# Two transformer layers on eight cores: short stages share blocks, two experts' weights split earlier

### What does this kernel compute?

```python
x = _layernorm(x + _L0_attn_ref(x, ...))      # causal, 16 heads of 8, 1024 tokens per sequence
x = _layernorm(x + _L0_ffn_ref(x, ...))
x = _layernorm(x + _L1_attn_ref(x, ...))      # causal, 16 heads of 64 over 256 rows
x = _layernorm(x + _L1_ffn_ref(x, ...))

# _L0_ffn_ref: a second attention, a projection, then 8 experts with top 2
attn = jax.nn.softmax(scores, axis=-1)
ao = jnp.einsum('bhst,bhtv->bhsv', attn, V)
mla_out = ao @ o_w + o_b
probs = jax.nn.softmax(mla_out @ router_w + router_b, axis=-1)
topw, topi = jax.lax.top_k(probs, TOPK)
h1 = jax.nn.gelu(einsum(mla_out, w1) + b1); h2 = einsum(h1, w2) + b2
return hs + 0.3 * jnp.einsum('bse,ebsd->bsd', combine, h2)

# _L1_ffn_ref: 14 experts with top 2
result = jnp.clip(x + moe_out, -100.0, 100.0)
```

### What was edited?

Several stages are put into one block, so that between them engines wait for each other's semaphores and not at a barrier: norm0 with project1; attn1 with route0; moe0 with norm1; norm2, moe1 and norm3. In norm0 part of X is written by VectorE, the own tokens' transpose comes from matmuls with four scaled identities that GpSimd makes, and two of the five projection units run before X is complete. The w1 of the first two experts is split within attn1's block. The numbers of warming matmuls in norm0 and route0 go from 14 + 7 to 8 and from 8 to 3. In the last norm the sum of X and acc moves from GpSimd to VectorE. The diff, without the lines that only change their indentation, and cut:

```diff
 class Phase:
-    @contextmanager
-    def block(self):
+    @staticmethod
+    def run(nc, *parts):
+        phases = [next(part) for part in parts]
         if Phase.done:
-            self.nc.clear_and_free_semaphores(Phase.done)
-        with self.buffers:
-            with self.nc.Block() as block:
-                yield block
-        Phase.done = self.semaphores
+            nc.clear_and_free_semaphores(Phase.done)
+        with ExitStack() as buffers:
+            for ph in phases:
+                buffers.enter_context(ph.buffers)
+            with nc.Block() as block:
+                for part in parts:
+                    with suppress(StopIteration):
+                        part.send(block)
+        Phase.done = [s for ph in phases for s in ph.semaphores]
...
 def project_phase(nc, K, hb, tag, layer, queries, load=None, context=None):
-    banks = Banks(ph, [K.bank(i) for i in range(6)])
+    banks = Banks(ph, [K.bank(i) for i in (context.projections if context else range(6))])
+    def project(pe, n):
+        (kind, a, cols), w = units[n], banks.claim(pe, banks.place(n))
         if load:
+            pe.wait_ge(load.s_xt, a // BANK + 1)
+        elif kind == 1:
+            pe.wait_ge(context.s_own, 1)
         else:
+            pe.wait_ge(context.s_xt, a // BANK + 1)
...
+    first = (0, 3) if context else ()
+    if context:
+        context.project, context.round, context.rest = project, round_, rest
+    block = yield ph
...
 def attention_phase(nc, K, hb, tag, jobs, scale, late, plan, ahead=(), first=False, spare=None):
+    def context_done(pe):
+        for i in range(2):
+            if jobs[i:last - late + 1:2]:
+                pe.wait_ge(s_ctc[i], 16 * HG * len(jobs[i:last - late + 1:2]))
+        for n in range(last - late + 1, last + 1):
+            banks.read(pe, work["pack", n, 0])
+        pe.wait_ge(s_oe, len(jobs))
+        pe.wait_ge(s_p, len(tile_no))
+    K.context_done, K.loaded = context_done, (s_ahead, 16 * len(ahead))
...
+                if kind == "sums" and n == last and spare:
+                    spare.round(act)
...
+class Context:
+    projections = (4, 3, 2, 5, 6)
...
+        @block.gpsimd
+        def _(pool):
+            for i in range(SHARE):
+                pool.tensor_scalar(mine[:, i, :], K.ident[:], hb.own[:, i:i + 1], 0.0, ALU.mult, ALU.add).then_inc(s_mine, 1)
+            for n in range(NB):
+                pool.tensor_tensor(z[:, n], X[:, CB * n:CB * n + CB, :], hb.bo[:].unsqueeze(1).broadcast_to([P, CB, D]),
+                                   ALU.add).then_inc(s_z, 1)
...
+            K.load_table(act, ACT.Sqrt)
+            for n in range(NB):
+                act.wait_ge(s_var, n + 1)
+                act.activation(std[:, n, :], var[:, n, :], ACT.Sqrt).then_inc(s_std, 1)
+                if n:
+                    transposed(n - 1)
+                act.wait_ge(s_rs, n + 1)
+                for c in range(CB if not n else CB // 2):
+                    act.activation(X[:, CB * n + c, :], z[:, n, c, :], ACT.Identity, bias=shift[:, n, c:c + 1],
+                                   scale=rs[:, n, c:c + 1]).then_inc(s_x, 1)
+            self.round(act, 0)
+            transposed(NB - 1)
+            act.wait_ge(self.s_picked, 1)
+            act.activation(K.xto[:].rearrange("p (c t) -> p c t", c=OC), own_ps, ACT.Copy).then_inc(self.s_own, 1)
...
+            dve.wait_ge(s_rs, NB)
+            for c in range(CB // 2, CB):
+                dve.tensor_scalar(X[:, CB + c, :], z[:, 1, c, :], rs[:, 1, c:c + 1], shift[:, 1, c:c + 1], ALU.mult,
+                                  ALU.add).then_inc(s_x, 1)
...
+            self.rest(dve, 0)
+            self.rest(dve, 3)
...
+            K.keep_warm(pe, CONTEXT_WARM)
+            for n in range(NB):
+                pe.wait_ge(s_x, CB * (n + 1))
+                for c in range(CB):
+                    last = pe.transpose(K.bank(n)[:, P * c:P * c + P], X[:, CB * n + c, :], K.ident[:])
+                last.then_inc(s_t, 1)
+                if not n:
+                    pe.wait_ge(s_mine, SHARE)
+                for i in range(CB * n // OC, CB * (n + 1) // OC):
+                    for c in range(OC):
+                        last = pe.matmul(K.bank(6 + c)[:, 0:P], X[:, OC * i + c, :], mine[:, i, :], start=(i == 0),
+                                         stop=(i == SHARE - 1))
+                if not n:
+                    self.project(pe, 0)
+                    self.project(pe, 3)
+            last.then_inc(self.s_picked, 1)
+CONTEXT_WARM = 8
...
+def norm_phase(nc, K, tag, add, out=None, split=False, router=None, entry=None, table=0):
+        if add == "moe":
+            dve.wait_ge(*K.added)
+            dve.wait_ge(s_z, 1)
+            then(dve.scalar_tensor_tensor(z[:], K.acc[:], 0.3, z[:], ALU.mult, ALU.add))
...
+        else:
+            dve.wait_ge(*K.added)
+            then(dve.tensor_tensor(z[:], X[:], K.acc[:], ALU.add))
+            then(dve.tensor_scalar(z[:], z[:], -100.0, 100.0, ALU.max, ALU.min))
+            then(dve.tensor_tensor(z[:], z[:], X[:], ALU.add))
...
+        dve.tensor_scalar(X[:, 1, :], z[:, 1, :], rs[:, 1:2], shift[:, 1:2], ALU.mult, ALU.add).then_inc(s_x, 1)
...
-def route_phase(nc, K, hb, tag, rw):
+class Route:
+    def round(self, act):
+        K, ex = self.K, self.ex
+        act.wait_ge(*K.loaded)
+        for e in range(ex.ready):
+            act.activation(ex.firsth[:, e, :], ex.w1[:, e, :], ACT.Copy).then_inc(self.s_wh, 1)
...
+            K.context_done(pe)
             pe.matmul(w, hb.hw[1][:, 3, :], hb.ctc[:, 0:OWN], start=True, stop=True).then_inc(s_y, 1)
-            K.keep_warm(pe, 8)
+            K.keep_warm(pe, ROUTE_WARM)
...
+        @block.gpsimd
+        def _(pool):
+            for e in range(ex.ready):
+                pool.wait_ge(self.s_wh, e + 1)
+                pool.tensor_tensor(ex.firstl[:, e, :], ex.w1[:, e, :], ex.firsth[:, e, :].bitcast(F32), ALU.subtract)
...
+ROUTE_WARM = 3
...
 def experts_phase(nc, K, ex, tag, weights, floor, plus, entry, ahead=(), later=(), split=False):
-            for e in range(0 if split else E):
+        for e in range(E if split else ex.ready, E):
                 act.activation(ex.w1h[:, e, :], ex.w1[:, e, :], ACT.Copy).then_inc(s_wh, 1)
...
+        entry.wait_logits(dve)
...
+        K.added = s_acc, OC * (E + 1)
...
-                if not split:
-                    pe.wait_ge(s_ws, e + 1)
+            if not split and e >= ex.ready:
+                pe.wait_ge(s_ws, e + 1 - ex.ready)
...
+        entry.wait_split(pe)
...
 def build(nc, t):
+        ex0.split_ahead(nc, stack, 2)
...
-        norm_phase(nc, K, "norm0", hb.X, hb.XT, "context", hb=hb)
-        project_phase(nc, K, hb, "project1", 1, K.xto[:])
+        context = Context(nc, K, hb)
+        Phase.run(nc, context.part(), project_phase(nc, K, hb, "project1", 1, K.xto[:], context=context))
-        attention_phase(nc, K, hb, "attn1", [Job(g, 0, OWN, False) for g in range(G)], (HD // 2) ** -0.5, 2, OWN_PLAN,
-                        ex0.loads(t, 0))
-        route_phase(nc, K, hb, "route0", K.router[0][0])
+        route = Route(nc, K, hb, K.router[0][0], ex0)
+        Phase.run(nc, attention_phase(nc, K, hb, "attn1", [Job(g, 0, OWN, False) for g in range(G)], (HD // 2) ** -0.5, 2, OWN_PLAN,
+                        ex0.loads(t, 0), spare=route), route.part())
...
+                Phase.run(nc, experts_phase(nc, K, ex0, "moe0", K.router[0], 0.0, 1e-8, Entry(), later=second,
...
+                          norm_phase(nc, K, "norm1", "moe"))
+            Phase.run(nc, rows_phase(nc, K, rw, "attn2", HS ** -0.5, ex0.w1, ex1, 16 * len(second), ROW_PLAN))
+            entry = Entry()
+            Phase.run(nc, norm_phase(nc, K, "norm2", "rows", split=True, router=K.router[1][0], entry=entry),
+                      experts_phase(nc, K, ex1, "moe1", K.router[1], 1e-10, 0.0, entry, split=True),
+                      norm_phase(nc, K, "norm3", "clip", out=t["out"], table=3))
```

More of the change, by code:

```diff
@@ L9 @@
-from contextlib import ExitStack, contextmanager
+from contextlib import ExitStack, suppress
 import concourse.bass as bass
@@ new lines, in project_phase, with _ @@
+    first = (0, 3) if context else ()
+    if context:
+        context.project, context.round, context.rest = project, round_, rest
+    block = yield ph
+    if load:
+        block.sync(load.sync)
+        block.gpsimd(load.gpsimd)
+    else:
+        @block.gpsimd
+        def _(pool):
+            pool.wait_ge(context.s_z, NB)
+            pool.memset(hb.qp[MROW:, :, 0:nq].bitcast(F32), 0.0)
+    @block.tensor
+    def _(pe):
+        if load:
+            load.tensor(pe)
+        for n in range(len(units)):
+            if n not in first:
+                project(pe, n)
@@ new lines, in _ @@
+    @block.scalar
+    def _(act):
+        if load:
+            act.wait_ge(load.s_clear, 1)
+            act.activation(K.table[:, 0:1], K.maskq[:, 0:1], ACT.Identity)
+            act.wait_ge(load.s_w, 48)
```

(204 more changed lines are left out.)

1355 lines of the change are left out of this document (600 added, 755 removed).

### What did one profiled run look like?

How to read it: one execution, slowest core, us unless ns; L and a number is a source line. 1 busy time by engine, 2 the same in 40 slices (tenths; PEclk the granted TensorE clock), 3 DMA queues, 4 the chain that set the end, 5 groups by cost and what they waited for, 6 DMA issues and landing times. The chain is left out here.

```text
span 411.9 us, 7710 instructions; the slowest of 8 cores (405.4 to 411.9 us)
## 1 busy us (share of the span) xinstructions
PE 368.9 (90%) x2627; PEld 244.2 (59%) x2627; DVE 260.3 (63%) x724; ACT 226.8 (55%) x451; POOL 116.4 (28%) x179
## 2 busy tenths in 40 slices
PE   4889999999999996788999997968899999997991
PEld 2545556665656564443676755835486776575991
DVE  7489999989786600638987503634579885524533
ACT  1233386778788872453667775437166744306443
POOL 6003542721304341105550004105002756301000
PEclk9999999999999997899999998989899999998998
DMA  5060320000000000014007002982644000000000
GB/s 135 2 154 2 76 50 4 10 2 10 3 10 9 3 10 8 0 34 104 8 11 205 5 5 74 270 239 44 153 112 103 2 0 2 2 2 1 2 1 13
DMA packets 25718, 19.33 MB, mean 47 GB/s; under 512 B 11600, under 2 KB 23088, under 8 KB 25552
## 3 DMA queue, kind: packets, MB, share of 16 engines
q1 hardware_dynamic: 25248, 18.45, 17.9%
q0 software_dynamic: 432, 0.39, 0.5%
HBM read 11.09 MB, written 1.18 MB: 30 GB/s over the span
## 5 line engine op out<-in xcount | busy, mean ns | idle before, releaser
L557 ACT ACTIVATE attn_pr<-psum 128x512 f32<-128x512 f32 (+1 forms) x216 | 110.0, 593 | 39.4 <-PE psum L693 38.6
L616 DVE TENSOR_REDUCE attn_mx<-psum 128x1 f32<-128x512 f32 x128 | 78.9, 680 | 10.1 <-PE psum L681 9.7
L681 PE MATMUL psum<-kpad,qp 128*128 128x512 f32 (+3 forms) x256 | 82.4, 391 | 2.1 <-DVE mz L612 0.8
L693 PE MATMUL psum<-qp,kpad 128*128 128x256 f32 (+3 forms) x320 | 78.5, 335 | 0.1
L693 PEld LDWEIGHTS psum<-qp,kpad 128*128 128x128 f32 x320 | 51.7, 188 | 23.5 <-ACT attn_pr L557 12.4
L612 DVE CUSTOM_DVE_ANT_0 psum<-psum,maskq_sb 128x128 f32<-128x128 f32 (+3 forms) x128 | 58.4, 524 | 9.6 <-PE psum L681 9.1
L681 PEld LDWEIGHTS psum<-kpad,qp 128*128 128x128 f32 x256 | 45.3, 192 | 19.2 <-issue 5.1
L706 PE MATMUL psum<-attn_pr,v 128*32 128x256 f32 (+3 forms) x640 | 54.5, 449 | 0.0
L514 POOL TENSOR_SCALAR kpad<-kc,rows_sb,onerow_sb 128x512 fp32r<-128x512 f32 x48 | 36.1, 769 | 43.5 <-PE psum L661 35.5
L141 PE MATMUL psum<-maskq_sb 128*128 128x512 bf16 (+1 forms) x127 | 35.8, 417 | 8.2 <-PEq L69 4.6
L521 POOL TENSOR_SCALAR_AFFINE_SELECT attn_pr<-attn_pr 128x512 f32<-128x512 f32 x32 | 20.2, 635 | 69.1 <-ACT attn_pr L557 69.1
(11 more groups left out here) (188 smaller groups left out, 543.2 us busy)
## 6 DMA issues: line engine op xcount, KB each, us to landing
ex_w<-in_w SPq DMA_DIRECT2D x44, 128.0 KB, 3.1
kc<-khi SPq DMA_DIRECT2D x12, 128.0 KB, 2.3
attn_qa<-attn_qa SPq DMA_DIRECT2D x4, 256.0 KB, 3.3
attn_kb<-attn_ka SPq DMA_DIRECT2D x2, 512.0 KB, 5.0
attn_values<-attn_vs SPq DMA_DIRECT2D x2, 512.0 KB
ex_w<-attn_values SPq DMA_DIRECT2D x2, 512.0 KB
kc<-klo SPq DMA_DIRECT2D x6, 128.0 KB, 2.3
qp<-qhi SPq DMA_DIRECT2D x6, 128.0 KB, 2.4
```

Source lines behind the costliest of these rows:

```text
L557: act.activation(pr[chunk_no[n, c] % RING][:, j:j + heads, a:a + w], tiles[at % TILES][:, 0:heads * w].rearrange("p (j q) -> p j q", q=w), ...
L616: last_read = dve.reduce_max(dst, w[:, 0:heads * keys].rearrange("p (j k) -> p j k", j=heads), AX.X, negate=True)
L681: last = pe.matmul(w[:, keys * h:keys * h + keys], qp[:, job.g, q:q + P], kpad[:, job.g, j + h, BANK * x:BANK * x + keys], start=True, sto ...
L693: last = pe.matmul(tiles[at % TILES][:, job.at(c, h)], kpad[:, job.g, j + h, P * c:P * c + P], qp[:, job.g, job.q0 + a:job.q0 + job.qw], s ...
```

### What were the times without the change?

| | us |
|---|---|
| median of 3 runs | 413.41 |
| lowest, highest | 411.59, 423.67 |
| the profiled execution | 413.94 |
| its span, slowest core (3) | 411.9 |
| spans of the eight cores | 405.4 to 411.9 |
| PE busy | 368.9 (90%) |
| DVE busy | 260.3 (63%) |
| ACT busy | 226.8 (55%) |
| GpSimd busy | 116.4 (28%) |
| `keep_warm`, L141, x127 | 35.8 |
| ScalarE table load, x9, each | 1.283 |

### What did the forecast say?

No engine is full; short chains between VectorE, ScalarE and TensorE, a barrier after each, lie on the path to the end. Savings 4 + 4.7 + 1.5 + 1.0 + 1.4 = 12.6 us, 1 given back: 402 us, range 398 to 407.

### Faster or slower?

New time over old: 0.976, so faster.

The changed kernel took 402.47 us (median of 4 runs, 401.91 to 403.29), the kernel before 413.04 us (median of 4, 411.59 to 423.67). The ratio is 0.976, 95% interval 0.972 to 0.980: 2.4% faster. In some executions of most kernels two to eight cores show a clock near 0.91 and the time is 2 to 3% longer (the 423.67 us counts as one), so times are compared without these, and the experiments, which ran on two chips at other times, are mostly read core by core.

A forecast was written before the change was run, and what follows sets the result against it.

The forecast's parts named there:

- norm0 and project1: From X's second half to attn1: about 7 us remain of 11.6, GpSimd's identities delaying the first sum up to 1; saves 4.
- moe0 into norm1: Between moe0's last sum and norm1: 4.3 us saved as norm1's chain follows at once, 0.4 by VectorE's chunk; 4.7 together.
- route0 and moe0's start: Ahead of moe0's first gelu: gelu earlier by two roundings of 0.4 and by fewer warm matmuls and a barrier, 0.8; saves 1.5.
- norm2 into moe1: Between norm2 and moe1: saves a barrier and the wait for a table load, 1.0 us.
- The last stage: Ahead of norm3 to the end: saves its 1.48 us idle and a chunk, less one more sum of 0.43; 1.4 us.
- the chunk of X on VectorE: In the last stage: a chunk saved, counted within that stage's 1.4 us.
- The 1 us given back for TensorE's clock: At attn1's start: with fewer warming matmuls it may begin at the lower clock; 1 us taken off the saving.
- The rival that was feared: SyncE's issues still end moe0's merged block, moving most of 4.7 us; attn1 starts at low clock: 407 us; 0.18 within 2%.

### Why was the prediction right, and where its terms were not?

Forecast were 402 us, range 398 to 407, and faster by over 2% at 0.80; measured were 402.5 us and 2.4%. The main cause is that TensorE, VectorE and ScalarE stood still at block ends, most of all behind SyncE. Before, VectorE idled 4.32 us between the first experts' last sum and the next norm on the slowest core and 1.37 on a fast one. On the slowest, SyncE was still issuing the second experts' loads until 2.79 us after that sum, and a block ends only when every engine has; afterwards the gap was 0.03 on all. With only that barrier put back the gap was 1.8 to 4.9 us and the kernel took 406.6 us, 0.982 of the kernel before on that chip. With the barrier put back but eight of the loads issued in the next block, it was 1.24 us on all eight cores. That separates the two halves of the gain: of the 4.3 us on the slowest core about 1.3 are the barrier and GpSimd's sum behind it, and 3.0 SyncE.

- norm0 and project1, the norm ahead of the second attention and its projections, forecast 4: 3.5 on the slowest core (19.77 to 16.23) and 3.1 on core 5. With the two old stages put back the stretch was 19.3 to 19.8 us again. The parts of the forecast came out as well: from the start of X's second half to the last values it took 7.1 us and not 11.6, forecast about 7, and GpSimd's identities delayed the first sum by 1.0, forecast up to 1.
- moe0 into norm1, the first experts into the next norm, forecast 4.3 for the gap and 0.4 for a chunk of X on VectorE: 4.29 and 0.94 on the slowest core, 1.34 and 0.40 on core 5. The chunk gave its 0.39 on both. The other 0.55 was not in the forecast: before, after the stall, the 14 warming matmuls of the slowest core ran at the lower clock and took 4.83 us, not core 5's 3.18, and X, complete at 279.08, was transposed only at 279.73. Nor was a cost in the forecast: GpSimd's sum for the norm now falls into moe0's start and lengthens the router's chain by 0.37 us (5.59 us with the barrier put back, 5.95 without).
- route0 and moe0's start, forecast 1.5, though its two parts, two roundings of 0.4 and 0.8 for fewer warming matmuls and a barrier, add to 1.6: 0.66 and 0.64, together 1.3. The 0.66 is the warming. Before, eight of these matmuls ended at 251.92 and the router's product, whose input was ready at 250.70, came at 251.76; with three it waits no longer. The barrier ahead of the output projection gave nothing (0.30 us from its input to the projection, 0.35 afterwards). Two roundings are 0.61, since ScalarE starts one every 0.3 us or so, not every 0.4. And the step from there to the sum was another than the forecast had: the first sum waits for the router's weights, whose exp stands behind the same roundings, and not for the down products behind the first gelu. Both came 0.61 us earlier, and TensorE had ended its other work only 0.1 to 0.2 us before the weights were made, so the number came near by luck. Without the split ahead the first sum came 0.97 us later, about 0.6 by the exp and 0.4 by the router's chain itself.
- norm2 into moe1, the norm ahead of the second experts and their start, forecast 1.0: 0.68 on the slowest core, 1.1 on a fast one. With the blocks apart again it was 0.8 longer than on the best cores, 0.2 longer than on the worst.
- The last stage, forecast 1.4: 0.9. The step that failed is the chunk of X on VectorE. X was complete 0.39 us sooner after its scale was known (0.49 for one chunk on each engine, not 0.88 for two on ScalarE), but the end came no sooner: from norm3's statistics to the end 5.4 before and 5.3 to 5.5 after, and 4.8 with the three stages in three blocks. The store landed 1.34 us before the end in the changed kernel, 1.04 before the change and 0.84 with three blocks. So the merged block makes what follows the store longer; that it is the freeing of its larger set of semaphores is only a guess from the code, and not tried.
- The 1 us given back for TensorE's clock, since the next attention might begin at the lower clock: not paid. The attention took 66.86 us and before 66.82. The lower clock did come, but earlier, where nothing waited for it: on core 1 the eight warming matmuls took 3.18 us. From X on TensorE has transposes, gathers and projections to do, so from 170 to 178 us the granted clock is 1.00, where before it was 0.83 and then 0.75. What that was worth by itself is not measured. Fewer warming matmuls alone would not have done it on most cores: with the old two stages and the second seven left out, seven of eight cores had the projections wholly or partly at a clock of 0.50 and gained nothing to 0.9 us; the eighth kept 1.00 and gained 2.2.

The windows of both kernels, before (core 3) and after (core 1), the clock in the third column from the end:

```profile
170.00:174.00 4.00, 1.88 (x10) 1.16 (x8) 2.15 (x7) 2.93 (x7) 0.00 (x0) 0.83 0.00 0
174.00:178.00 4.00, 3.27 (x10) 1.46 (x9) 0.00 (x0) 0.50 (x2) 0.52 (x1) 0.75 0.00 0
```

```profile
170.00:174.00 4.00, 3.36 (x24) 2.88 (x25) 3.12 (x15) 2.84 (x7) 0.00 (x0) 1.00 0.00 0
174.00:178.00 4.00, 3.57 (x25) 2.85 (x22) 2.88 (x6) 2.67 (x5) 0.00 (x0) 1.00 0.00 0
```

The Trainium skill, page "TensorE: Matmul & The Clock Gate", section "HAM oscillation — how this bites in real kernels", says that waits between short bursts of matmuls put the engine back to its low clock, and advises ordering the loops so that it stays busy. The two windows agree, 0.83 and 0.75 against 1.00.

The rival that was feared, that SyncE's issues would now end the merged block, did not come about, but not by much. In the changed kernel the block's last work is the copy of the transposed X. Core 4 ends its issues at 270.13 and that copy at 270.35; on core 3 the two are at 269.51 and 270.51. An issue takes 0.43 us or more here, so by this estimate one more load in that block would have been seen on core 4.

The slowest core became 11.8 us shorter (411.9 to 400.1), core 5 8.7. The difference is mostly the stall, 3.0 us. What is left between the cores comes from two places. attn2, the third attention, takes 86.1 us on three cores and 87.6 to 87.8 on five, with the clock at 0.83 in 280 to 290 us on the longer ones that were looked at (cores 1, 3 and 6) and 1.00 on cores 4 and 5. And norm0 begins anywhere from 161.0 to 162.9 us.

### What carries over to other kernels?

A barrier waits for the engine that only issues transfers, too: read its last issue against the others' last work before pricing a barrier, and do it on the slowest core, where the wait was 4.3 us against 1.4 on the fastest. Moving some issues to a block with slack gets most of that back without merging anything: the gap was then 1.24 us on all cores. Warming matmuls that stand in a chain cost what the chain waits for them. Leaving five of eight out of a short chain gave 0.66 us, with the clock still at 1.00 behind them; leaving out seven where TensorE then had a pause gave almost nothing on most cores, since what followed ran at the lower clock. So read the granted clock behind them after the change. And when a number comes out as forecast, follow the chain back from the operation that was to come earlier, as here it was another than the one forecast.

### What did the hardware show that was not expected?

SyncE's issue of the same 28 loads of 128 KB took 15.4 us on one core and 17.4 on another in one execution, 0.55 and 0.62 each. Most single issues took 0.43 to 0.47 us, a few up to 1.50, and one load just ahead of them 0.43 on one core and 1.53 on the other. What makes the few long is not shown. The Trainium skill, page "DMA: Bandwidth & Descriptors", section "Issuing engines are not separate DMA queues", says that the time an issuing sequencer needs is usually small beside the transfer. For one load the trace agrees: on the slowest core the issue took 0.46 us and the load landed 4.4 us after its start (medians of the 28). But 28 issues in a row add up, and the barrier waited for them and not for the transfers, of which the last landed at 277.2, 1.1 us after the next norm's first sum had begun. In the kernel before the issues ended up to 2.8 us after the last sum, and up to 3.5 where only that barrier was put back.

A short VectorE operation takes longer while GpSimd works. In moe0's router chain most operations on two tensors take 0.44 to 0.66 us while it makes low parts, and the same lines 0.17 once it has ended; the reductions beside them take 0.17 all along. The chain was 5.59, 5.95 or 6.31 us long with 4.2, 4.8 or 6.2 us of GpSimd's work beside it.
